# The front of a two-block transformer kernel: other queues, other order of weights, single tiles, dummy products

## The chip, the cores and the metric

The kernel runs on one core of a Trainium2 chip. The metric is the device time of one execution in microseconds (us); lower is better. A core has five engines that run side by side, each in program order: TensorE (matrix products and transposes, PE in the rows; its weight loads are PEld), VectorE (DVE), ScalarE (ACT), GpSimd (POOL) and SyncE (SP), which only issues transfers here. They wait for one another on semaphores. Transfers issued on SyncE and on ScalarE go through two queues, onto the same 16 DMA engines.

## The reference, cut to what matters

Input: x of 2 x 1024 x 128, in float32. Two residual blocks follow.

```
x = x + attention(layernorm(x))     # one head of width 128, full 1024 x 1024 softmax, per batch
x = x + ffn(layernorm(x))           # two layers of: token shift, q/k/v of 8 heads of 64,
                                    # rotary tables, windows of 64 tokens (own and one back),
                                    # wo, residual; then layernorm, gated GELU of width 341, w2, residual
```

In the first block q and k are `h @ W.T + b`, turned by a table: `q = q*t + rotate(q)*t`. The kernel multiplies the rotation into the weights once, so that each projection needs one product and one multiplication with the table. Scores are built from a high and a low part of each factor: `hi*hi + hi*lo + lo*hi`, where the high part is the value rounded by a copy and the low part is what is left. The weights of the second block (wqkv, and w1 with the norm's gain) are split in the same way.

## The kernel before, in words

The 2048 tokens are 16 tiles of 128 (`T = 16`, eight to a batch). Four tiles make a group (`GT = 4`, four groups).

Front, `build` from line 375 on: SyncE issues the loads in a fixed order (lines 379 to 389): first half of batch 0, second half of batch 0, first half of the rope table, batch 1, second rope half, masks and scales (`mid`), w1, the rotary tables (`xpos`), wqkv, wo, w2. ScalarE issues `pack` (attention weights, biases and the rotation, 321 KB) and the identity (`eye_z`). TensorE multiplies the rotation into two weights and transposes the third (lines 1782 to 1785, the setup), and ScalarE copies the result to `waT`.

VectorE makes the statistics of the first two groups, tile by tile; GpSimd takes the inverse root (`first_rstd`, line 338 is the helper that issues it); VectorE normalises four tiles of a group (`normalise(n)`, line 1144), TensorE transposes them (`transposes(n, bank)`, line 1791), ScalarE copies them out, and TensorE makes keys, queries and values (`projection`, line 1797; `values_out`, line 1803). VectorE applies bias and table (`keys`, `queries`), ScalarE rounds to the high part (`high`, line 756), and the low part is left to GpSimd (`low`, line 503) or, for group 1's keys and group 0's queries, to VectorE (lines 1189 and 1191). Groups 2 and 3 go through the same steps later, between the tiles of the attention.

Attention runs as a software pipeline: `attend(astep)` calls `astep(0)` to `astep(9)` on every engine, and after that follows a list of steps written out by hand. In `astep(j)` TensorE makes the scores of tile j-1 (`run_S`), the transposes of a group when j is 4 or 5, the transposes of the exponentials of tile j-2 (`run_T`) and the product with the values for tile j-3 (`run_AV`). VectorE takes the residual of tile j-4 (`run_x1`), then the maximum of tile j-1 (`run_mx`), and at j = 2 and 3 `normalise(2)` and `normalise(3)`, at j = 3 followed by the sum that makes `b1` (line 1246). Before TensorE transposes group 2 it waits for `s_b1`, since both use one bank. ScalarE copies the transposed exponentials (`run_Tc`), takes the exponentials (`run_ex`, line 774), and at j = 2, 3 and 4 makes the high parts of wqkv for layer 0, wqkv for layer 1 and w1.

GpSimd's list at the front: three memsets (counted by `s_zero`), three inverse roots, the low part of group 0's keys, the low part of group 1's queries, the gain products `w1g` for both layers (line 622), two copies of the mask, the identity in bf16, three low parts of wqkv for each layer (`weights_low`, line 524), the low parts of w1 (`up_low`), and then tables and token rows.

Of the kernel before, what the change touches and what calls it, by code (L numbers as in the profile page):

```python
# [23 lines left out]
ALU = mybir.AluOpType  # L24
ACT = mybir.ActivationFunctionType
AX = mybir.AxisListType

P = 128
B, N, D = 2, 1024, 128
TB = N // P  # L30
T = B * TB
DEPTH = 2
# [9 lines left out]
GT = R  # L42
# [101 lines left out]
def build(nc, d, out):  # L144
    ctx = ExitStack()
    with ctx:
# [3 lines left out]
        def sem(name):  # L150
            return ctx.enter_context(nc.semaphore(name))
# [14 lines left out]
        eye = eye_z[:, 1:1 + P]  # L166
# [88 lines left out]


        s_x = [sem(f"s_x{n}") for n in range(3)]
        s_eye, s_pack, s_mid, s_w1, s_xpos, s_wqkv, s_w2 = (sem("s_" + n) for n in "eye pack mid w1 xpos wqkv w2".split())
        s_rope = [sem(f"s_rope{n}") for n in range(2)]

        s_zero = sem("s_zero")
# [99 lines left out]
        def need(eng, s, v):  # L361

            if v > waited.get((eng.engine, s.name), 0):
                eng.wait_ge(s, v)
                waited[eng.engine, s.name] = v

        def group(g):
            return slice(g * GT * P, (g + 1) * GT * P)
# [8 lines left out]
        def _(sp):  # L377
            x0 = d["x"][0].rearrange("(t p) d -> p t d", p=P)
            sp.dma_start(x_in[:, 0:GT, :], x0[:, 0:GT, :]).then_inc(s_x[0], 16)
            sp.dma_start(x_in[:, GT:TB, :], x0[:, GT:TB, :]).then_inc(s_x[1], 16)  # L380
            sp.dma_start(rope[:, 0:N // 2], d["rope"][:, 0:N // 2]).then_inc(s_rope[0], 16)
            sp.dma_start(x_in[:, TB:T, :], d["x"][1].rearrange("(t p) d -> p t d", p=P)).then_inc(s_x[2], 16)
            sp.dma_start(rope[:, N // 2:N], d["rope"][:, N // 2:N]).then_inc(s_rope[1], 16)
            sp.dma_start(mid[:, :], d["mid"]).then_inc(s_mid, 16)
            sp.dma_start(w1[:, :, :, :], d["w1"]).then_inc(s_w1, 16)
            sp.dma_start(xpos[:, :, :, :], d["xpos"]).then_inc(s_xpos, 16)
            sp.dma_start(wqkv[:, :, :], d["wqkv"]).then_inc(s_wqkv, 16)
            sp.dma_start(wo[:, :, :, :], d["wo"]).then_inc(s_w2, 16)
            sp.dma_start(w2[:, :, :, :], d["w2"]).then_inc(s_w2, 16)

# [103 lines left out]
        def _(gp):  # L494
# [5 lines left out]
            def low(n, o, full, high, ready, done):  # L500

                need(gp, ready, n)
                gp.tensor_tensor(o, full, high.bitcast(F32), ALU.subtract).then_inc(done, 1)
# [17 lines left out]
            def weights_low(l, n):  # L521

                cols = slice(n * INNER, (n + 1) * INNER)
                gp.tensor_tensor(wqkv_l[:, l, cols], wqkv[:, l, cols], wqkv_h[:, l, cols].bitcast(F32), ALU.subtract).then_inc(s_wl, 1)
# [89 lines left out]
            first_rstd(1, slice(GT, TB))  # L614
            first_rstd(2, slice(TB, T))
            low(1, kTl[:, group(0)], kT32[:, 0, :], kTh[:, group(0)], s_kh, s_kl[0])
            gp.wait_ge(s_kl[1], 1)
            low(2, ql[:, group(1)], qT32[:, 1, :], qh[:, group(1)], s_qh, s_ql[1])
            gp.wait_ge(s_mid, 16)
            gp.wait_ge(s_w1, 16)  # L620
            for l in range(DEPTH):
# [6 lines left out]
            for l in range(DEPTH):  # L628
                gp.wait_ge(s_wh, l + 1)
                for n in range(3):  # L630
                    weights_low(l, n)
            gp.wait_ge(s_wh, DEPTH + 1)
            up_low(0, 0)
            up_low(0, 1)
# [104 lines left out]

        @block.scalar  # L740
        def _(act):
            act.dma_start(pack[:, :], d["pack"]).then_inc(s_pack, 16)
            act.dma_start(eye_z[:, :], d["eye"]).then_inc(s_eye, 16)
            act.wait_ge(s_wpe, 1)
# [33 lines left out]
            def astep(j):  # L778
                if j in (4, 5):
                    transposed(j - 2, 7)  # L780
                if has(j, 2):
                    run_Tc(j - 2)
                if has(j, 1):
                    run_ex(j - 1)
                if j == 2:
                    high(1, qT32, qh, s_aq, s_qh)
                if j in (5, 6):
                    high(j - 3, kT32, kTh, s_ak, s_kh)
                if j in (7, 8):
                    high(j - 5, qT32, qh, s_aq, s_qh)  # L790
                if j in (2, 3):
                    need(act, s_wqkv, 16)
                    act.activation(wqkv_h[:, j - 2], wqkv[:, j - 2], ACT.Copy).then_inc(s_wh, 1)
                if j == 4:
                    act.wait_ge(s_wg, DEPTH)
                    act.activation(w1_h[:], w1g[:], ACT.Copy).then_inc(s_wh, 1)

# [328 lines left out]
        def _(dve):  # L1126
# [12 lines left out]
            def normalise(n):  # L1139

                need(dve, s_axT, n - 1)
                for k in range(GT):
                    t = n * GT + k
                    last = dve.tensor_scalar(xn[n][:, k * D:(k + 1) * D], x_in[:, t, :], mv[:, t, 0:1], rstd[:, t:t + 1],
                                             ALU.subtract, ALU.mult)
                last.then_inc(s_xn, 1)

            def keys(n, bank):

# [627 lines left out]
        @block.tensor  # L1777
        def _(pe):

            pe.wait_ge(s_pack, 16)  # L1780
            for a in range(2):
                pe.matmul(ps[:, 0, a * P:(a + 1) * P], wa[:, a, :], turn, start=True, stop=True)
# [3 lines left out]

            def transposes(n, bank):

                need(pe, s_xn, n + 1)
                for k in range(GT):  # L1790
                    last = pe.transpose(ps[:, bank, k * P:(k + 1) * P], xn[n][:, k * D:(k + 1) * D], eye[:, :])
                last.then_inc(s_axT, 1)

# [5 lines left out]
            def values_out(n, bank):  # L1799
# [3 lines left out]
                    last = pe.matmul(ps[:, bank, k * P:(k + 1) * P], xnT[:, n % 2, k * P:(k + 1) * P], waT[:, 2, :], start=True, stop=True)  # L1803
                last.then_inc(s_apv, 1)

            transposes(0, 2)
            transposes(1, 3)
            pe.wait_ge(s_waT, 1)
# [836 lines left out]
```

## Time and profile before

| what | value |
|---|---|
| time, median of 3 runs | 413.62 us (412.03 to 413.75) |
| time of the profiled execution | 413.62 us |
| its span, first to last instruction | 411.8 us |
| TensorE busy over the span | 397.8 us, 97% |
| TensorE weight loads | 353.3 us, 86% |
| VectorE, ScalarE, GpSimd busy | 331.2, 323.0, 301.4 us |
| chain that ended last, TensorE's share | 89% |

Of the chain, ScalarE and transfers hold 3% each, VectorE 2%, GpSimd 1%. The profiled execution lies at the median of the runs; 1.8 us of its time lie outside the span. Times in the rows count from the start of the span. The share of busy time is a mean over the whole kernel; a change of the front is read from the front's own stretches.

### The profile page before, as it was taken

The page shows a single profiled execution, that of the slowest core. Times are in us where ns is not written, and L with a number is a line of the kernel's source. Part 1 is how long each engine was busy: PE and PEld are TensorE (multiplying, and loading weights), DVE is VectorE, ACT ScalarE, POOL GpSimd, SP SyncE. Part 2 cuts the span into 40 slices and gives each one's busy share as a digit, 9 for nine tenths or more (in the row PEclk, how much of TensorE's full clock was granted, in tenths as well). Part 3 has the DMA queues.
Part 4 walks back from the last instruction along what each step waited for, and adds up shares of the span by engine and source line. Part 5 has one row for each costly group of instructions (what it writes and reads, how often), then busy time and mean ns, then how long its engine had stood idle before and what let it go on. Part 6 is the DMA issues. An engine that isn't in the chain of part 4 may idle for free.

```text
span 411.8 us, 12213 instructions
## 1 busy us (share of the span) xinstructions
PE 397.8 (97%) x4489; PEld 353.3 (86%) x4489; DVE 331.2 (80%) x862; ACT 323.0 (78%) x693; POOL 301.4 (73%) x334
## 2 busy tenths in 40 slices
PE   3999979999999999999999999999999999999997
PEld 3688878888998988999989898989898999989887
DVE  5685656998788877988888889888989888887765
ACT  2287544587687679989898998989898989898953
POOL 2249875978396876997877878788888888889331
PEclk9999998999999999999999999999999999999999
DMA  8800001001312011111111211211222122211111
GB/s 264 356 8 0 2 10 38 9 8 42 68 38 64 20 30 40 40 43 39 42 40 40 45 41 43 44 42 41 53 45 51 40 47 47 48 42 45 40 29 40
DMA packets 29843, 20.86 MB, mean 51 GB/s; under 512 B 20326, under 2 KB 24550, under 8 KB 29528
## 3 DMA queue, kind: packets, MB, share of 16 engines
q1 hardware_dynamic: 29496, 19.69, 19.0%
q8 instruction: 36, 0.59, 0.6%
q10 hardware_dynamic: 288, 0.39, 0.3%
q14 instruction: 23, 0.19, 0.2%
HBM read 6.43 MB, written 1.05 MB: 18 GB/s over the span
## 4 chain that ended last, share of the span: by engine, by line
PE 89%; ACT 3%; DMA 3%; DVE 2%; SPq 1%; issue 1%; POOL 1%; ACTq 0%; POOLq 0%; DVEq 0%
PE ps L320 10%; PE ps L322 9%; PE ps L321 9%; PE ps L1905 8%; PE ps L1929 7%; PE ps L1894 7%; PE ps L1979 6%; PE ps L1839 5%; PE ps L1987 3%; PE ps L2007 3%; PE ps L2025 3%; PE ps L1921 3%; PE ps L1946 3%; PE ps L1832 3%; PE ps L1888 3%; PE ps L1797 2%
## 5 line engine op out<-in xcount | busy, mean ns | idle before, releaser
L802 ACT ACTIVATE arena<-ps,arena,yy 128x128 f32<-128x128 f32 x256 | 93.5, 469 | 14.7 <-DVE arena L1270 14.4
L338 POOL TENSOR_TENSOR yy<-mm,minus_half 128x17 f32<-128x17 f32 (+2 forms) x36 | 100.1, 2781 | 3.0
L1265 DVE TENSOR_REDUCE arena<-ps 128x4 f32<-128x512 f32 x64 | 43.2, 678 | 12.7 <-PE ps L1894 12.4
L1252 DVE TENSOR_TENSOR arena<-ps,xtab 128x512 f32<-128x512 f32 x64 | 43.8, 684 | 7.2 <-PE ps L322 6.2
L557 POOL TENSOR_TENSOR arena<-arena 128x512 f32<-128x512 f32 x32 | 41.0, 1282 | 6.6 <-DVE arena L1255 6.3
L562 POOL TENSOR_TENSOR arena<-arena 128x512 f32<-128x512 f32 x32 | 40.9, 1278 | 5.2 <-DVE arena L1255 5.1
L1255 DVE TENSOR_TENSOR arena<-ps,xtab 128x512 f32<-128x512 f32 x64 | 43.5, 680 | 0.0
L320 PE MATMUL ps<-wqkv_h,qh 128*128 128x512 f32 x96 | 43.1, 449 | 0.0
L1404 DVE TENSOR_REDUCE mm<-arena 128x16 f32<-128x1024 f32 x32 | 38.7, 1209 | 0.4 <-ACT arena L886 0.2
L1905 PEld LDWEIGHTS ps<-arena 128*64 128x64 f32 x1024 | 32.6, 137 | 6.5 <-issue 5.7
L322 PE MATMUL ps<-wqkv_h,ql 128*128 128x512 f32 x96 | 38.0, 396 | 0.0
L321 PE MATMUL ps<-wqkv_l,qh 128*128 128x512 f32 x96 | 37.8, 393 | 0.0
L1905 PE MATMUL ps<-arena 128*64 128x65 f32 x1024 | 37.3, 225 | 0.4 <-DMA arena<-arena 0.4
L540 POOL TENSOR_TENSOR arena<-arena,yy 128x512 f32<-128x512 f32 x32 | 33.5, 1046 | 3.1 <-POOL yy L338 2.9
L1929 PE MATMUL ps<-wo,arena 128*128 128x128 f32 x256 | 34.3, 277 | 0.9 <-ACT arena L858 0.9
L1894 PE MATMUL ps<-arena 64*64 64x128 f32 x1024 | 33.4, 269 | 0.0
L1929 PEld LDWEIGHTS ps<-wo,arena 128*128 128x128 f32 x256 | 31.1, 191 | 1.6 <-issue 0.9
L1894 PEld LDWEIGHTS ps<-arena 64*64 64x64 f32 x1024 | 30.1, 133 | 2.3
L1839 PEld LDWEIGHTS ps<-arena 128*128 128x128 f32 x256 | 30.1, 192 | 1.4 <-issue 1.1
L1839 PE MATMUL ps<-arena 128*128 128x128 f32 x256 | 31.3, 275 | 0.0
L320 PE MATMUL ps<-kTh,w_h 128*114 128x256 f32 x96 | 29.3, 306 | 0.1
L1276 DVE SCALAR_TENSOR_TENSOR arena<-ps,b,arena 114x256 f32<-114x256 f32 (+1 forms) x48 | 21.7, 476 | 9.6 <-ACT arena L872 8.4
(142 smaller groups left out, 1098.3 us busy)
## 6 DMA issues: line engine op xcount, KB each, us to landing
arena<-arena SPq DMA_DIRECT2D x64, 130.0 KB, 2.3
arena<-in_wqkv SPq DMA_DIRECT2D x1, 1536.0 KB, 12.8
arena<-in_xpos SPq DMA_DIRECT2D x1, 1024.0 KB, 9.8
arena<-xs SPq DMA_DIRECT2D x32, 32.0 KB
out<-x_in SPq DMA_DIRECT2D x16, 64.0 KB, 1.6
arena<-xs SPq DMA_DIRECT2D x32, 31.8 KB
arena<-x2s SPq DMA_DIRECT2D x30, 32.0 KB
arena<-x2s SPq DMA_DIRECT2D x30, 31.8 KB
```

The source lines that it names most:

```text
L320: eng.matmul(o, hi, wh, start=start, stop=False)
L321: eng.matmul(o, hi, wl, start=False, stop=False)
L322: return eng.matmul(o, lo, wh, start=False, stop=stop)
L338: gp.tensor_tensor(y, x, minus_half[:, 0:x.shape[1]], ALU.pow).then_inc(done, 1)
L802: last = act.activation(pr[:, s % 2, b, c, :], ps[:, bank("sc", g)[b], c * P:(c + 1) * P], ACT.Exp, bias=nb[:, s, b * HP + c:b * HP + c + ...
L1252: dve.tensor_tensor(qk[:, r, a, :].rearrange("p (h c) -> p h c", h=H), ps[:, b, :].rearrange("p (h c) -> p h c", h=H), xtab[:, 2 * a, row: ...
L1255: return dve.tensor_tensor(halves(t2[:, a, :]), halves(ps[:, b, :])[:, :, ::-1, :], xtab[:, 2 * a + 1, row:row + 1, :].rearrange("p o (b c ...
L1265: return dve.tensor_reduce(out=mx[:, s, b * HP:(b + 1) * HP], in_=ps[:, bank("sc", g)[b], :].rearrange("p (c n) -> p c n", c=HP), axis=AX. ...
L1839: last = pe.matmul(ps[:, bank("AV", g), 0:P], paT[:, g % 2, c * P:(c + 1) * P], va[:, g // TB * TB + c, :], start=(c == 0), stop=(c == TB ...
L1894: last = pe.matmul(ps[W * w:W * (w + 1), bank("sc", g)[b], c * P:(c + 1) * P], qT[rows, s % 2, c, W * w:W * (w + 1)], kT[rows, c, s * P + ...
L1905: last = pe.matmul(ps[W * w:W * (w + 1), bank, c * (DH + 1):(c + 1) * (DH + 1)], prT[:, b, c, W * w:W * (w + 1)], v[:, s, h, :], start=Tru ...
L1929: last = pe.matmul(ps[:, bank("wo", g), 0:P], oT[:, s % 2, c, :], wo[:, g // T, c, :], start=c == 0, stop=c == HP - 1)
```

## The change

It has five parts, all ahead of the second block.

1. The second half of batch 0 is issued on ScalarE's queue, ahead of `pack` and the identity, and no longer on SyncE's.
2. wqkv is loaded in two transfers, one for each layer, each with a semaphore: layer 0 ahead of `xpos`, layer 1 behind it. ScalarE makes its high parts one step earlier, at j = 1 and 2, and that of w1 at j = 3.
3. `normalise` counts up its semaphore at every tile, and `transposes` waits for each tile by itself.
4. GpSimd makes the low part of group 1's queries behind layer 0's low weights.
5. TensorE makes seven products of zeros with zeros as soon as GpSimd's memsets are done, ahead of the setup, and two more between the setup and the first transposes. Nothing reads their results.

```
-            sp.dma_start(x_in[:, GT:TB, :], x0[:, GT:TB, :]).then_inc(s_x[1], 16)
...
+            sp.dma_start(wqkv[:, 0, :], d["wqkv"][:, 0, :]).then_inc(s_wqkv[0], 16)
             sp.dma_start(xpos[:, :, :, :], d["xpos"]).then_inc(s_xpos, 16)
-            sp.dma_start(wqkv[:, :, :], d["wqkv"]).then_inc(s_wqkv, 16)
+            sp.dma_start(wqkv[:, 1, :], d["wqkv"][:, 1, :]).then_inc(s_wqkv[1], 16)
...
             low(1, kTl[:, group(0)], kT32[:, 0, :], kTh[:, group(0)], s_kh, s_kl[0])
-            gp.wait_ge(s_kl[1], 1)
-            low(2, ql[:, group(1)], qT32[:, 1, :], qh[:, group(1)], s_qh, s_ql[1])
             gp.wait_ge(s_mid, 16)
             gp.wait_ge(s_w1, 16)
...
                 for n in range(3):
                     weights_low(l, n)
+                if l == 0:
+                    gp.wait_ge(s_kl[1], 1)
+                    low(2, ql[:, group(1)], qT32[:, 1, :], qh[:, group(1)], s_qh, s_ql[1])
...
+            act.dma_start(x_in[:, GT:TB, :], d["x"][0].rearrange("(t p) d -> p t d", p=P)[:, GT:TB, :]).then_inc(s_x[1], 16)
             act.dma_start(pack[:, :], d["pack"]).then_inc(s_pack, 16)
...
-                if j in (2, 3):
-                    need(act, s_wqkv, 16)
-                    act.activation(wqkv_h[:, j - 2], wqkv[:, j - 2], ACT.Copy).then_inc(s_wh, 1)
-                if j == 4:
+                if j in (1, 2):
+                    need(act, s_wqkv[j - 1], 16)
+                    act.activation(wqkv_h[:, j - 1], wqkv[:, j - 1], ACT.Copy).then_inc(s_wh, 1)
+                if j == 3:
                     act.wait_ge(s_wg, DEPTH)
                     act.activation(w1_h[:], w1g[:], ACT.Copy).then_inc(s_wh, 1)
...
-                    last = dve.tensor_scalar(xn[n][:, k * D:(k + 1) * D], x_in[:, t, :], mv[:, t, 0:1], rstd[:, t:t + 1],
-                                             ALU.subtract, ALU.mult)
-                last.then_inc(s_xn, 1)
+                    dve.tensor_scalar(xn[n][:, k * D:(k + 1) * D], x_in[:, t, :], mv[:, t, 0:1], rstd[:, t:t + 1],
+                                      ALU.subtract, ALU.mult).then_inc(s_xn, 1)
...
+            def warm(count):
+
+                for n in range(count):
+                    pe.matmul(ps[:, 7, 0:P], x2s[:, 0, :], x2s[:, 0, :], start=True, stop=True)
+
+            pe.wait_ge(s_zero, 3)
+            warm(7)
             pe.wait_ge(s_pack, 16)
...
-                need(pe, s_xn, n + 1)
                 for k in range(GT):
+                    need(pe, s_xn, GT * n + k + 1)
                     last = pe.transpose(ps[:, bank, k * P:(k + 1) * P], xn[n][:, k * D:(k + 1) * D], eye[:, :])
...
+            warm(2)
             transposes(0, 2)
             transposes(1, 3)
```

## Rows read from the trace of the kernel before

**Rows 1.** Stages: length, busy by engine (PE, PEld, DVE, ACT, POOL), clock, DMA.

```profile
9.76:14.00 4.24, 4.24 (x8) 2.22 (x9) 2.96 (x18) 1.58 (x3) 1.64 (x1) 1.00 1.04 434
30.08:59.70 29.62, 29.49 (x207) 25.67 (x205) 17.84 (x42) 17.76 (x25) 25.95 (x29) 1.00 0.01 2
59.70:61.90 2.20, 0.00 (x1) 0.00 (x0) 0.81 (x3) 0.37 (x2) 2.20 (x3) 0.97 0.14 30
61.90:65.20 3.30, 3.21 (x8) 2.59 (x9) 0.55 (x3) 0.28 (x1) 1.41 (x2) 0.50 0.13 26
```

**Rows 2.** The chain that ended last, projections at the front: start, length, what.

```profile
10.87 4.19 PE ps L1797 x6
...
16.85 0.86 PE ps L1797 x2
```

**Rows 3.** DMA issues, the two input halves: KB, us to landing.

```profile
x_in<-in_x SPq DMA_DIRECT2D x1, 256.0 KB, 4.0
...
x_in<-in_x SPq DMA_DIRECT2D x1, 256.0 KB, 4.5
```

**Rows 4.** Timeline of TensorE: start, length, instruction, idle before.

```profile
4.03 0.80 PE L1782 MATMUL ps<-arena 128*128 128x128 f32 x2 [4.03 <-DMA arena<-in_pack]
...
5.76 0.45 PE L1785 MATMUL ps<-eye_z,arena 128*128 128x128 f32 x1
...
17.34 0.59 PE L320 MATMUL ps<-kTh,qh 128*128 128x512 f32 x1
...
30.08 0.60 PE L1791 MATMUL ps<-eye_z,arena 128*128 128x128 f32 x4
```

**Rows 5.** Timeline of VectorE.

```profile
16.55 0.69 DVE L1191 TENSOR_TENSOR ql<-arena,qh 128x512 fp32r<-128x512 f32 x1
...
23.12 1.12 DVE L1144 TENSOR_SCALAR arena<-x_in,mv,rstd 128x128 f32<-128x128 f32 x4
...
26.47 1.42 DVE L1144 TENSOR_SCALAR arena<-x_in,mv,rstd 128x128 f32<-128x128 f32 x1
27.81 0.35 DVE L1144 TENSOR_SCALAR arena<-x_in,mv,rstd 128x128 f32<-128x128 f32 x1
28.08 0.79 DVE L1144 TENSOR_SCALAR arena<-x_in,mv,rstd 128x128 f32<-128x128 f32 x1
28.78 0.91 DVE L1144 TENSOR_SCALAR arena<-x_in,mv,rstd 128x128 f32<-128x128 f32 x1
29.61 0.15 DVE L1246 TENSOR_TENSOR b<-arena,ps 114x12 f32<-114x12 f32 x1
```

**Rows 6.** Timeline of GpSimd.

```profile
12.14 1.64 POOL L338 TENSOR_TENSOR rstd<-var,minus_half 128x8 f32<-128x8 f32 x1 [3.60 <-DVE var L1137]
...
26.53 1.28 POOL L503 TENSOR_TENSOR ql<-arena,qh 128x512 fp32r<-128x512 f32 x1 [10.97 <-ACT qh L756]
27.91 0.88 POOL L622 TENSOR_SCALAR arena<-arena 128x684 f32<-128x684 f32 x1
28.77 0.84 POOL L622 TENSOR_SCALAR arena<-arena 128x684 f32<-128x684 f32 x1
...
30.94 7.46 POOL L524 TENSOR_TENSOR wqkv_l<-arena,wqkv_h 128x512 fp32r<-128x512 f32 x6
```

**Rows 7.** Timelines of GpSimd and VectorE, a collision in the second block.

```profile
80.49 1.27 POOL L557 TENSOR_TENSOR arena<-arena 128x512 f32<-128x512 f32 x1
...
80.82 0.96 DVE L1270 SCALAR_TENSOR_TENSOR arena<-arena,yy 128x4 f32<-128x4 f32 x1
```

**Rows 8.** Timeline of ScalarE.

```profile
21.66 0.19 ACT L774 ACTIVATION_READ_ACCUMULATOR arena<-ps,nbias 128x1 f32 x1
...
23.75 1.03 ACT L768 ACTIVATE arena<-ps 128x1024 f32<-128x1024 f32 x1 [1.89 <-PE ps L1832]
...
26.27 1.49 ACT L793 ACTIVATE wqkv_h<-arena 128x1536 fp32r<-128x1536 f32 x1
...
28.55 1.12 ACT L774 ACTIVATE arena<-ps,nbias 128x1024 f32<-128x1024 f32 x1
```

## What the change does to the time: the prediction

> **What bounds the kernel now.** I read the busy time by stages first, then the chain of waits, then the timelines of the engines around the edits. The stage from 30.08 to 59.70 us shows the bound: TensorE is busy for 29.49 of 29.62 us and VectorE, ScalarE and GpSimd for 17.8 to 26 [rows 1]. From 30 us on, then, a shift of TensorE's work reaches the end one for one, but for the 2.20 us at 59.70 in which it has nothing. All edits lie ahead of 34 us. There the timelines show two gates, and the reader is to see them: the first scores start at 17.34 us [rows 4], right after VectorE's low part of the queries, which starts at 16.55 and takes 0.69 [rows 5]; and four transposes at 30.08 [rows 4] wait in the code for b1, which VectorE writes at 29.61, behind the four tiles of normalise(3) [rows 5]. I call the distance in time from the first gate s, and from the second D; the forecast is their sum.
>
> **The input's second half on ScalarE's queue.** It landed 4.5 us after an issue that came right behind that of the first half, which landed 4.0 us after its own [rows 3], so near 5.7 us; VectorE was working through the first half's four statistics, aggregates and variance until then and waited for it nowhere. Its gain is nothing. What it costs: pack, first in that queue till now, landed at 4.03 us, where the first setup product starts [rows 4]. Now it stands second, as the second half did in SyncE's queue, and is 65 KB larger: I estimate 6.0 us. The first input half now shares its time with 256 KB of equally small rows in place of pack: 0 to 0.3 us later. A rule of the Trainium skill bears on it (DMA: Bandwidth & Descriptors, Issuing engines are not separate DMA queues): transfers of all queues interleave on the same engines, and another issuer only saves issue time. By that rule the edit is worth nothing by itself, as by the rows; the trace agrees in so far as pack and the first half, from two queues at one time, landed at 4.03 and 4.7 us.
>
> **Dummies and single tiles.** The column of the granted clock says 1.00 until 14 us, but three projections take 4.19 us there and one takes 0.86 later [rows 2]: the lower of the two levels (1.2 GHz) at first, then 2.4 GHz. TensorE had worked 4.24 us without a break before that [rows 1]. Seven dummies start near 1.3 us, when GpSimd's three memsets are done. At the lower level each takes some 0.43: the 4.19 are two projections of 1.67 and one of 0.86, and a dummy has a quarter of the columns. They end near 4.4 us, before pack: hidden. Were they as long as the setup product's 0.80 [rows 4], they would end at 6.9 and put all that follows on TensorE 0.9 later. [...]
>
> **GpSimd's order at the front.** VectorE's low parts wait for high parts, and these for keys and queries, which can't start before the last variance, about 12.0 (GpSimd's inverse root starts on it at 12.14 and takes 1.64, to 13.8 [rows 6]). So GpSimd's low(1), 1.28 as its like at 26.53 [rows 6], holds 13.8 to 15.1. VectorE would have kTl ready to run at 14.2. Does GpSimd stop it? At 80.82 a VectorE operation with two inputs in SBUF, 128x4, takes 0.96 us and ends as GpSimd's 1.27 us addition from 80.49 does [rows 7]; normalise tiles show the same below. So kTl runs 15.1 to 15.8 and ql to 16.5: s = -0.85. But GpSimd, which used to stop at 15.55 for a wait of 11 us, now goes straight to two gain products of 0.88 [rows 6]. If one gets in ahead of ql, the scores start at 17.35; with the input 0.3 later, s = +0.35. Between these ends I take the middle: **s = -0.25**.
>
> **Weights by layer and their copies.** The transfers carry the same bytes, one issue more on SyncE and one less; the first layer's half now lands ahead of the tables, which GpSimd first reads at 43 us. ScalarE copies it right after its first exponential, which ends at 21.85 [rows 8], 1.49 us long [rows 8], into a wait of 1.89 us for transposes: hidden. In the next two steps it copies one tensor each, as before; only the step after them loses a copy, and there it stood idle anyway. No gain reaches TensorE.
>
> **What the early copy starts.** This is where I see the price. GpSimd made the low weights at 30.94 to 38.4, six operations in 7.46 us [rows 6], with no VectorE tile beside them. Now the first three start with the end of the first copy, 21.85 + 1.49 + 0.1 = 23.45 on the old clock (s moves all of it alike), and run at 1.24 each. At 23.12 VectorE normalises group 2: four tiles in 1.12 us with GpSimd idle; at 26.47 it did group 3 while GpSimd ran, and its tiles took 1.42, 0.35, 0.79 and 0.91, each stopped tile ending 0.08 after a GpSimd operation did [rows 5, 6]. Two tiles passed where GpSimd had a wait between operations, one where it had none. By that rule group 2's tiles end at 23.5, 24.8, 26.0 and 27.3; the maximum behind them ends at 28.5, just as ScalarE comes free for its exponential (28.55 [rows 8]). GpSimd now does low(2), 27.3 to 28.55, then the second layer's three. Group 3's tiles, from 28.5: two in the gap after low(2), one at 30.0, one at 31.3; b1 at 31.45 in place of 29.76. The transposes had 0.3 us of slack, so **D = +1.35**. Ends: 0 if two tiles pass in every gap (b1 near 30.0), +2.5 if one passes in each (32.5). Behind b1 VectorE's first residual and the maximum shift as well, but those had 0.66 us more room at ScalarE. Moving low(2) behind the weights costs nothing else: its result is next needed for the scores at 39.8.
>
> **Sum.** 413.62 (the profiled execution itself took that, which is the median too; 411.8 of it is the span) - 0.25 + 1.35 = 414.7 us.
>
> **The rivals.**
> Rival A, nothing stands in the way: tiles slip between GpSimd's operations and D is 0. For it: the first of the gaps at 26.5 to 29.7 let two tiles pass, and if group 2's tiles were done before the copy, group 3 would meet no more than it did before. Against it: at 23.45 two of group 2's tiles are still to come, and low(2), of the weights' own size, held a tile for 1.42 us. Time: 412.8 to 413.9.
> Rival B, GpSimd's stream locks VectorE out, slower: one tile per operation in every gap, in normalise(3), D = 2.5, and one gain product ahead of ql, s = +0.35: 416.5. It decides (over +2.07 us) from the point where the gap after low(2) lets one tile through and not two. For it: the tiles of 0.79 and 0.91, one to a gap [rows 5]. Against it: the gap at 27.81 stood before waits, as this one does.
> The Trainium skill states such a lock (SBUF — State Buffer, SBUF: two separate sides): a VectorE operation that needs the port pair shared with GpSimd, and a GpSimd operation, exclude each other for a whole instruction. By that rule every tile waits for a whole operation and B's 416.5 us is due; the trace agrees for the tiles of 1.42, 0.79 and 0.91 us and not for that of 0.35.
> Rival C, faster: the break at 59.70 and the slow stretch behind it give way. The granted clock was 0.50 from 61.90 to 65.20, where eight products filled 3.21 us [rows 1]; at 2.4 GHz they would take about 1.6 less. With s = -0.85 and D = 0 that is 411.2. For it: the whole chain ahead of the break shifts. Against it: nothing in the edits shortens the chain of query copy, GpSimd's low part, token row and transfer that makes the break.
>
> **Chances.** Forecast 0.48 (its own range 413.9 to 415.7), A 0.18, B 0.20, C 0.14. Within 0.5% (2.07 us, about what a measurement of this kernel tells from no change) lie forecast and A: same 0.66, faster 0.14, slower 0.20. The range leaves C out and the top of B: 412.3 to 416.6.
>
> **What would show it.** First scores within 16.5 to 17.7 us. Pack near 6 us, with the setup products behind it and slow. normalise(2) longer than 1.12 us while GpSimd makes low weights, tiles of 1.2 us ending with its operations; b1 near 31 and a gap on TensorE ahead of the transposes that follow the fourth group of scores. Then the same distances up to 59.7. Wrong would make it: tiles of 0.3 us beside low weights (then A), a gain over 1 us already at the first scores, or a change in the break near 60 us.

## The result, and the profile after

The changed kernel takes **415.6 us** (median of 15 runs, 413.55 to 418.33) where the kernel before, timed beside it, takes 413.68 (15 runs, 411.65 to 414.51). The ratio of the two is 1.0077, with a 95% interval of 1.0056 to 1.0097, which is 2.3 to 4.0 us: by this ratio slower by more than the 0.5% that the prediction set as its bound. The medians alone differ by 1.9, which is 0.46%. The profiled execution of the changed kernel took 416.7 us and its span 414.9, against 413.62 and 411.8 before, so the two profiles differ by 3.1 us, and it is these 3.1 us that the rows below account for. They hold for this execution: the 15 runs lie in four groups, of 413.55 to 414.37 (four runs), 415.34 to 415.6 (four), 416.49 to 417.19 (four) and 418.24 to 418.33 (three), and only this one, of the third group, was traced.

Stages of the changed kernel (columns as in [rows 1]): the gap ahead of the four transposes, what follows it, the stretch up to where the old 59.70 stood, and the stretch behind the late break.

```profile
7.70:11.00 3.30, 3.06 (x14) 2.68 (x14) 3.16 (x17) 1.15 (x3) 0.48 (x1) 0.50 1.05 405
...
29.14:32.02 2.88, 0.00 (x1) 0.01 (x1) 2.88 (x5) 0.75 (x1) 2.88 (x4) 0.92 0.00 0
32.02:34.95 2.93, 2.93 (x13) 2.93 (x14) 2.03 (x6) 0.67 (x2) 0.65 (x1) 0.50 0.00 0
34.95:59.70 24.75, 24.75 (x169) 21.33 (x169) 14.45 (x34) 13.21 (x20) 12.91 (x14) 1.00 0.00 1
...
65.90:69.20 3.30, 3.30 (x10) 2.49 (x9) 1.50 (x4) 0.25 (x2) 0.44 (x1) 0.52 0.13 28
```

TensorE has nothing for 2.88 us, in which VectorE and GpSimd are both busy throughout. Then it works 2.93 us without a break at a granted clock of 0.50, which is 1.2 GHz, and only then at 2.4 GHz. At 59 us it is still at work where it stood idle before; its break comes later and is as long (2.28 us), and a slow stretch stands behind it, as in [rows 1]. So this execution has three stretches at half clock, at 7.70, at 32.02 and at 65.90, and its mean granted clock over the span is 0.988; the kernel before has one, and 0.996. That mean is on record for every run: in 7 of the changed kernel's 15 (414.15 to 415.6 us) it is 0.995 to 1.00, which leaves room for one such stretch at most.

DMA issues of the changed kernel (queue, KB, us to landing): the two input halves, pack, the identity.

```profile
x_in<-in_x SPq DMA_DIRECT2D x1, 256.0 KB, 3.6
x_in<-in_x ACTq DMA_DIRECT2D x1, 256.0 KB, 4.0
...
arena<-in_pack ACTq DMA_DIRECT2D x1, 321.0 KB, 5.5
...
eye_z<-in_eye ACTq DMA_DIRECT2D x1, 64.5 KB, 6.2
```

Timeline of TensorE (beside [rows 4]).

```profile
6.75 0.49 PE L1791 MATMUL ps<-arena 128*128 128x128 f32 x2 [2.25 <-DMA arena<-in_pack]
8.07 0.47 PE L1794 MATMUL ps<-eye_z,arena 128*128 128x128 f32 x1 [0.24 <-DMA eye_z<-in_eye]
...
16.37 0.47 PE L321 MATMUL ps<-kTh,qh 128*128 128x512 f32 x1
...
32.02 1.12 PE L1800 MATMUL ps<-eye_z,arena 128*128 128x128 f32 x4 [2.88 <-DVE b L1248]
```

Timeline of VectorE (beside [rows 5]). Of the two groups of four tiles some tiles are also shown singly, from narrower windows.

```profile
14.56 1.11 DVE L1191 TENSOR_TENSOR kTl<-arena,kTh 128x512 fp32r<-128x512 f32 x1
15.59 0.68 DVE L1193 TENSOR_TENSOR ql<-arena,qh 128x512 fp32r<-128x512 f32 x1
...
22.02 4.05 DVE L1147 TENSOR_SCALAR arena<-x_in,mv,rstd 128x128 f32<-128x128 f32 x4
...
24.76 1.32 DVE L1147 TENSOR_SCALAR arena<-x_in,mv,rstd 128x128 f32<-128x128 f32 x1
...
27.31 4.57 DVE L1147 TENSOR_SCALAR arena<-x_in,mv,rstd 128x128 f32<-128x128 f32 x4
...
30.95 0.94 DVE L1147 TENSOR_SCALAR arena<-x_in,mv,rstd 128x128 f32<-128x128 f32 x1
31.81 0.15 DVE L1248 TENSOR_TENSOR b<-arena,ps 114x12 f32<-114x12 f32 x1
```

Timeline of GpSimd (beside [rows 6]).

```profile
15.23 2.50 POOL L621 TENSOR_SCALAR arena<-arena 128x684 f32<-128x684 f32 x2
22.22 3.77 POOL L525 TENSOR_TENSOR wqkv_l<-arena,wqkv_h 128x512 fp32r<-128x512 f32 x3 [3.13 <-ACT wqkv_h L796]
25.96 1.27 POOL L504 TENSOR_TENSOR ql<-arena,qh 128x512 fp32r<-128x512 f32 x1
27.19 3.75 POOL L525 TENSOR_TENSOR wqkv_l<-arena,wqkv_h 128x512 fp32r<-128x512 f32 x3
30.90 1.77 POOL L529 TENSOR_TENSOR w_l<-arena,w_h 128x342 fp32r<-128x342 f32 x2
```

Timeline of ScalarE: the two copies of layer weights, and that of the up-projection's.

```profile
20.66 1.48 ACT L796 ACTIVATE wqkv_h<-arena 128x1536 fp32r<-128x1536 f32 x1
...
25.16 1.49 ACT L796 ACTIVATE wqkv_h<-arena 128x1536 fp32r<-128x1536 f32 x1
...
28.54 1.35 ACT L799 ACTIVATE w_h<-arena 128x1368 fp32r<-128x1368 f32 x1
```

Read side by side, the timelines of VectorE and GpSimd show where the time went. From 22.22 to 30.94 GpSimd runs seven operations without a wait, and of VectorE's eight normalise tiles only the first (22.02) and the last (30.95) start outside that stretch. Four tiles that took 1.12 us now take 4.05; the next four, 3.2 us long before, take 4.57. The tile of 24.76 ends at 26.08, 0.1 after GpSimd's third operation; the last, 30.95 + 0.94 = 31.89, ends 0.1 after the first of two further operations of 0.89 each does. The b1 sum stands behind the eighth tile and the transposes behind the b1 sum, which the chain that ended last repeats:

```profile
22.02 4.05 DVE arena L1147 x4
26.08 1.14 DVE nmax L1211
...
27.31 4.57 DVE arena L1147 x4
31.89 0.09 DVE b L1248
...
32.02 1.12 PE ps L1800 x4
33.13 1.71 PE ps L1842 x8
34.84 0.98 PE ps L1806 x2
```

**The sum of the 3.1 us.** First scores at 16.37 for 17.34: -0.97. From them to the four transposes 15.65 us (32.02 - 16.37) for 12.74 (30.08 - 17.34): +2.91. From the transposes to the values behind them 3.63 us (they start at 35.65) for 2.57 (32.65), with the clock at 0.50: +1.06. Together +3.00; the end of the span is 3.1 later.

### The profile page after: what moved, and what is told of

It is laid out like the page before. It is cut to its first block, busy times and chain, and to the rows that moved or that the text cites. A ratio compares the mean times of both kernels' runs of the same rounds, so it can differ in the third digit from the quotient of the medians.

```text
span 414.9 us, 12250 instructions
## 1 busy us (share of the span) xinstructions
PE 401.0 (97%) x4507; PEld 357.2 (86%) x4507; DVE 336.0 (81%) x862; ACT 323.3 (78%) x693; POOL 302.8 (73%) x334
## 4 chain that ended last, share of the span: by engine, by line
PE 88%; DVE 4%; DMA 3%; SPq 1%; ACT 1%; issue 1%; POOL 0%; ACTq 0%; DVEq 0%; POOLq 0%
PE ps L321 10%; PE ps L323 9%; PE ps L322 9%; PE ps L1915 8%; PE ps L1939 7%; PE ps L1904 7%; PE ps L1989 6%; PE ps L1849 5%; PE ps L1997 3%; PE ps L2017 3%; PE ps L2035 3%; PE ps L1956 3%; PE ps L1931 3%; PE ps L1842 3%; PE ps L1898 3%; DVE arena L1147 2%
## 5 line engine op out<-in xcount | busy, mean ns | idle before, releaser
L805 ACT ACTIVATE arena<-ps,arena,yy 128x128 f32<-128x128 f32 x256 | 93.7, 469 | 14.7 <-DVE arena L1272 14.4
L1267 DVE TENSOR_REDUCE arena<-ps 128x4 f32<-128x512 f32 x64 | 43.3, 679 | 12.7 <-PE ps L1904 12.5
```

The costliest lines, as they stand in the source:

```text
L805: last = act.activation(pr[:, s % 2, b, c, :], ps[:, bank("sc", g)[b], c * P:(c + 1) * P], ACT.Exp, bias=nb[:, s, b * HP + c:b * HP + c + ...
L1267: return dve.tensor_reduce(out=mx[:, s, b * HP:(b + 1) * HP], in_=ps[:, bank("sc", g)[b], :].rearrange("p (c n) -> p c n", c=HP), axis=AX. ...
```

## The experiments

The theory was that the low weights, started early by ScalarE's early copies, hold VectorE's tiles and through them b1. The rivals were that the front (late pack, dummies, transfers) costs the time, that TensorE's clock does by itself, or that the copies take ScalarE's own time. The runs came in three sets, each with the kernel before beside it: copies late, order alone, b1 first and odd tiles (before: 412.09 us), front alone, low weights held, pack first and mended (412.27), half pieces, no dummies and bias later (412.19). Each ratio is against the kernel before of its own set.

**Copies back in their old steps.** The changed kernel with

```
-                if j in (1, 2):
-                    need(act, s_wqkv[j - 1], 16)
-                    act.activation(wqkv_h[:, j - 1], wqkv[:, j - 1], ...)
-                if j == 3:
+                if j in (2, 3):
+                    need(act, s_wqkv[j - 2], 16)
+                    act.activation(wqkv_h[:, j - 2], wqkv[:, j - 2], ...)
+                if j == 4:
```

> The changed kernel, with ScalarE's three high-part copies back one step later (wqkv at j = 2 and 3, w1 at j = 4); all else stays. Lock theory (GpSimd's low weights stop VectorE's normalise tiles, b1 comes late, TensorE breaks off for 2.9 us and its clock falls): low weights start near 26.9 us, behind normalise(2) and (3), which take 1.12 us each; b1 near 27, the transposes behind the fourth scores near 29.1 instead of 32.0, first scores still near 16.4. Time 412.5 to 413.0, that is 0.7 to 1.2 under the kernel before. Rival (the loss comes from the front: pack and identity landing late, dummies, the clock at the lower level from 7.6 to 11 us): the time stays at 415 to 416.5.

Measured: 414.34 us, ratio 1.0052 (1.0029 to 1.0075). The timeline of VectorE:

```profile
23.07 1.11 DVE L1147 TENSOR_SCALAR arena<-x_in,mv,rstd 128x128 f32<-128x128 f32 x4
...
28.03 2.07 DVE L1147 TENSOR_SCALAR arena<-x_in,mv,rstd 128x128 f32<-128x128 f32 x4
```

The lock on the first four tiles is gone as the theory says (1.11 us for 4.05). On the second four it is not quite (2.07 for 4.57): GpSimd's low weights start at 28.68, amid them and not behind them as I had expected. b1 is back at 30.02, and no gap stands ahead of the transposes. The time didn't fall as far as expected: first scores came at 17.42 here and TensorE's clock was at 0.50 from 22.6 to 26.0; that these two hold the rest of the loss is argued and not shown. The loss is 0.52% where the changed kernel's is 0.77%, with intervals that overlap; the expected time was missed.

**Order alone.** The kernel before with only the weights by layer, the early copies and low(2) behind the first layer's low weights; input queue, dummies and tiles as they were.

```
+            sp.dma_start(wqkv[:, 0, :], d["wqkv"][:, 0, :]).then_inc(s_wqkv[0], 16)
...
-            gp.wait_ge(s_kl[1], 1)
-            low(2, ql[:, group(1)], qT32[:, 1, :], qh[:, group(1)], s_qh, s_ql[1])
...
+                if l == 0:
+                    gp.wait_ge(s_kl[1], 1)
+                    low(2, ql[:, group(1)], qT32[:, 1, :], qh[:, group(1)], s_qh, s_ql[1])
...
-                if j in (2, 3):
+                if j in (1, 2):
```

> The kernel before, with only wqkv in two loads, the copies one step earlier and GpSimd's low part of group 1's queries behind layer 0's low weights; the input half, the single tiles and the dummies stay as before. Lock theory: normalise(2) and (3) take 4 to 4.6 us each, b1 2 to 3 us late; besides, GpSimd's gain products now meet VectorE's low parts kTl and ql, first scores 17.4 to 18.8. Time 416 to 418.5. Rival (loss from the front edits): 413.2 to 413.9, no change.

Measured: 416.49 us, ratio 1.0095 (1.0071 to 1.0119). The timeline of VectorE, and the stage behind the gap:

```profile
23.07 4.04 DVE L1147 TENSOR_SCALAR arena<-x_in,mv,rstd 128x128 f32<-128x128 f32 x4
...
28.35 4.57 DVE L1147 TENSOR_SCALAR arena<-x_in,mv,rstd 128x128 f32<-128x128 f32 x4
...
32.84 0.15 DVE L1249 TENSOR_TENSOR b<-arena,ps 114x12 f32<-114x12 f32 x1
```

```profile
33.80:37.10 3.30, 3.30 (x12) 2.27 (x10) 1.45 (x4) 2.35 (x3) 0.00 (x0) 0.50 0.00 0
```

These parts alone make the whole loss, with the same groups of 4.04 and 4.57 us, the same gap and the same fall of the clock behind it. At the first scores they cost 0.08 us (17.42).

**Front alone.** The kernel before with the input half on ScalarE's queue, the nine dummies and the tiles handed over singly, and nothing of the order.

```
-            sp.dma_start(x_in[:, GT:TB, :], x0[:, GT:TB, :]).then_inc(s_x[1], 16)
+            act.dma_start(x_in[:, GT:TB, :], ...[:, GT:TB, :]).then_inc(s_x[1], 16)
...
+            pe.wait_ge(s_zero, 3)
+            warm(7)
...
+                    need(pe, s_xn, GT * n + k + 1)
```

> The kernel before, with only the input half on ScalarE's queue, the tiles handed over singly and the nine dummies; wqkv, the copies and GpSimd's order stay as before. Theory of two losses: first scores 16.4 to 17.6 by the clock of the run, normalise(3) 3.2 us as before, b1 at its old distance, no gap. Time from 0.9 under to 1.0 over the kernel before. Rival (the front edits carry the loss): 2 to 3 over.

Measured: 412.7 us, ratio 1.0012 (0.9993 to 1.0030). First scores start at 16.49, the transposes at 29.60. The front parts are harmless and, as far as the time shows, worth nothing: of the 0.85 us gained at the first scores 0.48 is left at the transposes.

**b1 ahead of the tiles.** The changed kernel, with VectorE's b1 sum moved from behind normalise(3) to ahead of it.

```
+                if j == 3:
+                    dve.wait_ge(s_mid, 16)
+                    dve.wait_ge(s_bpe, 1)
+                    dve.tensor_tensor(b1[:]..., b1_in, ps[0:HK, 7, 0:DEPTH * 2 * HC], ALU.add)...
                 normalise(3)
```

> The changed kernel, with VectorE's sum b1 ahead of normalise(3) instead of behind it. Lock theory with b1 as the gate: normalise(3) still takes 4.6 us, b1 near 27.4, the transposes near 29.1; then the first residual, still behind normalise(3), comes near 32.4 and holds the second value product by some 0.8 us. The clock does not fall there. Time 413.2 to 414.0. Rival (loss from the front): 415 to 416.5. If b1 is not the gate but the residual or maximum behind it: 415 as well, with the gap one step later.

Measured: 413.62 us, ratio 1.0025 (1.0007 to 1.0043). The timelines of VectorE and TensorE:

```profile
28.35 0.17 DVE L1239 TENSOR_TENSOR b<-arena,ps 114x12 f32<-114x12 f32 x1
28.43 4.51 DVE L1147 TENSOR_SCALAR arena<-x_in,mv,rstd 128x128 f32<-128x128 f32 x4
```

```profile
30.48 0.60 PE L1800 MATMUL ps<-eye_z,arena 128*128 128x128 f32 x4
...
33.45 2.05 PE L1849 MATMUL ps<-arena 128*128 128x128 f32 x16 [0.45 <-DVE x_in L1202]
```

The tiles are stopped as before, 4.51 us, but nothing urgent stands behind them: the transposes follow the fourth scores at once and the clock stays up. Later TensorE waits 0.45 us for the residual that stands behind the same tiles. So it is the position of b1 behind stopped tiles that makes the gap, not the stop as such.

**Low weights held.** The changed kernel, its low weights waiting for the last normalise tile.

```
+            gp.wait_ge(s_xn, T)
             (the loop over weights_low)
```

> The changed kernel, with one wait more on GpSimd: layer 0's low weights begin only when normalise(3) has handed over its last tile (ScalarE's copies stay early). Lock theory: normalise(2) and (3) 1.12 us each, b1 26.5 to 28, no gap of TensorE ahead of the transposes, no fall of the clock behind it; first scores as in the changed kernel, 16.4 to 17.6 by the clock. Time 0.5 over to 1.0 under the kernel before, some 2 to 3 us under the changed kernel. Rival (the loss lies in the early copies on ScalarE, not in GpSimd): as the changed kernel, with the gap in place.

Measured: 413.29 us, ratio 1.0010 (0.9989 to 1.0030). The timelines of VectorE and GpSimd:

```profile
22.27 1.11 DVE L1148 TENSOR_SCALAR arena<-x_in,mv,rstd 128x128 f32<-128x128 f32 x4
...
27.04 1.10 DVE L1148 TENSOR_SCALAR arena<-x_in,mv,rstd 128x128 f32<-128x128 f32 x4
```

```profile
28.23 3.76 POOL L525 TENSOR_TENSOR wqkv_l<-arena,wqkv_h 128x512 fp32r<-128x512 f32 x3 [8.89 <-DVE arena L1148]
```

ScalarE's early copies are still there; with GpSimd out of the way the eight tiles take 2.21 us and the loss is gone. That clears the copies and leaves GpSimd's low weights.

**Half pieces.** The changed kernel with each low-weight operation of 512 columns cut into two of 256.

```
+                for a in range(2):
+                    cols = slice(n * INNER + a * INNER // 2, n * INNER + (a + 1) * INNER // 2)
+                    last = gp.tensor_tensor(wqkv_l[:, l, cols], ...)
```

> The changed kernel, with each low-weight operation on GpSimd cut into two of 256 columns (twelve instead of six, the same elements); all else stays. If a stopped tile passes between two GpSimd operations, one to a gap, its wait halves: normalise(2) 2.0 to 2.6 us instead of 4.05, normalise(3) 2.4 to 3.0 instead of 4.57, b1 near 28 to 28.7, the transposes at 29.0 to 29.6 with no gap over 0.5 us and no fall of the clock behind it. Time 1.5 to 3 us under the changed kernel, within 1 of the kernel before. Rival (GpSimd holds VectorE off for as long as its stream lasts, or by its share of busy time): both stay at 4 us and more, time as the changed kernel.

Measured: 413.73 us, ratio 1.0031 (1.0015 to 1.0047). The timelines of VectorE and GpSimd:

```profile
23.08 2.40 DVE L1149 TENSOR_SCALAR arena<-x_in,mv,rstd 128x128 f32<-128x128 f32 x4
...
28.00 2.88 DVE L1149 TENSOR_SCALAR arena<-x_in,mv,rstd 128x128 f32<-128x128 f32 x4
```

```profile
23.27 4.20 POOL L526 TENSOR_TENSOR wqkv_l<-arena,wqkv_h 128x256 fp32r<-128x256 f32 x6 [3.14 <-ACT wqkv_h L798]
```

GpSimd does the same work in operations of 0.70 us instead of 1.26, and four tiles take 2.40 for 4.05 and 2.88 for 4.57. The wait of a tile goes with the length of one GpSimd operation and not with its bytes: one tile per operation.

**Odd tiles.** The changed kernel with each tile of normalise(2) and (3) cut into 127 columns and 1, to see whether an odd row length keeps VectorE off what it shares with GpSimd.

```
+                    for lo, hi in ((0, D),) if n < 2 else ((0, D - 1), (D - 1, D)):
+                        last = dve.tensor_scalar(xn[n][:, k * D + lo:k * D + hi], x_in[:, t, lo:hi], ...)
```

> The changed kernel, with each tile of normalise(2) and (3) written as 127 columns and 1 column, two instructions, an odd row length that should keep VectorE off the port it shares with GpSimd. Lock theory with the port as the cause: tiles of 0.2 to 0.4 us beside low weights of 1.25, normalise(3) under 1.8 us, b1 near 27.5, transposes near 29.1. Time 412.5 to 413.2. If VectorE is stopped by GpSimd in another way (any operand in SBUF): normalise(3) stays at 4.5 or more, time 415 to 417. Rival (loss from the front): tiles quick, time 415 to 416.5.

Measured: 417.2 us, ratio 1.0093 (1.0056 to 1.0129). The timeline of VectorE:

```profile
22.72 4.22 DVE L1148 TENSOR_SCALAR arena<-x_in,mv,rstd 128x127 f32<-128x127 f32 x8
...
28.17 4.94 DVE L1148 TENSOR_SCALAR arena<-x_in,mv,rstd 128x127 f32<-128x127 f32 x8
```

My assumption fell: tiles of 127 columns are stopped just as those of 128 are. Which property of the operation decides stays open. The eight runs lie far apart, three at 413.55 to 413.78 us and five at 417.11 to 418.2; the profile is of one of the five.

**Pack first.** The changed kernel with the second input half back on SyncE's queue (one line moved).

> The changed kernel, with the second input half back on SyncE's queue behind the first, so that pack is first on ScalarE's queue again; all else stays. Theory (two separate losses: the late pack makes TensorE the gate of the first scores where the clock is at the lower level; the lock on the normalise tiles makes b1 late): pack near 4.0 us, setup done by 7, first scores 16.5 to 17.0 in every run where the changed kernel had 16.4 to 17.5; b1 still 2 to 3 us late, transposes behind the fourth scores near 32 to 33. Time 0.3 to 1.0 us under the changed kernel, still 2 to 3 over the kernel before. Rival (the front edits carry the loss): within 0.5 of the kernel before. Rival (the late pack costs nothing, as VectorE is the gate): equal to the changed kernel.

Measured: 416.56 us, ratio 1.0095 (1.0071 to 1.0119); first scores at 16.24, transposes at 32.04. Setup starts earlier, at 4.42 for 6.75, but the first scores move by 0.13 and the transposes not at all: behind the gap the late pack costs nothing that shows. The expected gain did not come.

**No dummies.** The changed kernel without its nine dummy products.

```
-            warm(7)
...
-            warm(2)
```

> The changed kernel without the nine dummies. Theory: with pack late, setup runs at the lower level from 6.7 to 9.2, first scores 16.6 to 17.2 in every run, against 16.4 or 17.5 by the run; the record of the clock loses its early rise and fall. Gap and late b1 stay. Time within 0.7 of the changed kernel (the dummies are worth nothing on the mean). If the dummies were a gain: 1 us or more over the changed kernel; if they were a loss: 1 or more under it.

Measured: 417.13 us, ratio 1.0102 (1.0078 to 1.0127). First scores start at 17.96, later than expected: by the lengths of its products TensorE's clock rose only near 14.4 us, and the six projections of the front took 4.56 us. The gap and the fall behind it are the same. In this profile the dummies are worth 1.6 us at the first scores; in the time some 1 us by the middles of two intervals that overlap (1.0102 and 1.0077).

**Everything mended.** The changed kernel with pack first, low weights held, and copies at steps 1, 4 and 5.

```
+            sp.dma_start(x_in[:, GT:TB, :], x0[:, GT:TB, :]).then_inc(s_x[1], 16)
...
+            gp.wait_ge(s_xn, T)
...
+                if j in (1, 4):
+                    need(act, s_wqkv[j // 4], 16)
+                    act.activation(wqkv_h[:, j // 4], wqkv[:, j // 4], ...)
```

> A mended version: the changed kernel with pack first, GpSimd's low weights held until normalise(3) is done, and ScalarE's copies at j = 1 (layer 0), 4 (layer 1) and 5 (w1), out of the stretch from 24 to 31 us in which ScalarE's chain held TensorE. Theory: first scores 16.5 to 17.0, transposes behind the fourth scores 29.0 to 29.5, the group's copy on ScalarE right behind them; time 0.6 to 1.4 us under the kernel before. If one loss were still unnamed: at the kernel before or over it.

Measured: 412.42 us, ratio 0.9996 (0.9978 to 1.0013). First scores at 16.27, tiles of 1.11 us for four, transposes at 29.49. It beats the changed kernel and is equal to the kernel before, so the expected gain of 0.6 to 1.4 us is missed. Two of its stages show why the profile alone would mislead:

```profile
22.70:26.00 3.30, 3.30 (x12) 2.37 (x11) 1.44 (x3) 2.51 (x4) 0.00 (x0) 0.50 0.01 2
...
61.00:64.30 3.30, 3.26 (x15) 2.68 (x16) 1.88 (x5) 0.65 (x3) 1.41 (x2) 1.00 0.14 31
```

At 22.70 to 26.00, where the kernel before ran at 2.4 GHz, the clock is at 0.50: of the 1.07 us won at the first scores 0.59 reaches the transposes. Behind the break, where the profile of before has 0.50 [rows 1], it is at 1.00 here. From TensorE's first product behind the break to the end it is 348.66 us here (61.04 to 409.7) and 349.81 in the kernel before (61.99 to 411.8): that makes 1.15 of the other 1.5 us by which this span is shorter. It goes with none of the edits: the break is followed by the full clock in order alone, front alone, low weights held, no dummies and this kernel, and by half of it in all the others, the kernel before included.

**Bias products later.** The mended kernel with its 24 bias products one step later (j == 3 for j == 2), as a way around the stretch at 22.70.

> The mended version, with TensorE's 24 narrow bias products moved from behind the second scores to behind the third (j = 3 instead of 2), where TensorE waited for the second exponential. Theory: the transposes of the first exponential start near 20.4 instead of 21.6, the second's near 24 to 24.5, the transposes behind the fourth scores 0.5 to 1.0 us earlier than in the mended version; time 0.5 to 1.5 us under the kernel before, ratio 0.996 to 0.999. If ScalarE's or VectorE's chain is the gate there: no change against the mended version, ratio 0.999 to 1.000. If b1 becomes late again: over it.

Measured: 413.85 us, ratio 1.0028 (1.0006 to 1.0050). Transposes at 29.52: no gain. The mean granted clock is 0.991 to 0.996 in the six runs of 412.75 to 413.26 us and 0.988 in each of the six of 414.44 to 415.5, so TensorE's clock goes with this spread; what sets it is open.

From the profile of each kernel, the distance in us from the first scores to the four transposes, and whether a gap stands ahead of them:

```
                    first scores  transposes  distance  gap
before                     17.34       30.08     12.74  no
changed kernel             16.37       32.02     15.65  2.88
order alone                17.42       33.05     15.63  2.35
pack first                 16.24       32.04     15.80  2.41
no dummies                 17.96       33.60     15.64  2.86
odd tiles                  17.07       33.24     16.17  2.59
half pieces                17.42       31.01     13.59  0.16
copies late                17.42       30.91     13.49  no
mended, bias later   16.27,16.30 29.49,29.52     13.22  no
front alone                16.49       29.60     13.11  no
b1 first                   17.41       30.48     13.07  no
low weights held           16.63       29.69     13.06  no
```

Whatever else changes, the distance is 15.6 to 16.2 with early, whole low weights ahead of b1, and 12.7 to 13.6 without. Of the seven kernels between 13.0 and 13.6, six have in their profiles a slow stretch near 22 to 26 us that the profile of before has not (bias later has none either). Three of the kernels with a gap have it too (order alone, pack first, odd tiles). Their gaps are shorter, 2.35 to 2.59 us for 2.86 and 2.88, and their distances are not less: there the slow stretch is hidden in the wait for b1.

## Why the prediction was right, and where it was wrong

**The mechanism and its place were right.** Early low weights stop the normalise tiles, b1 comes late, and TensorE has a gap ahead of the transposes behind the fourth scores: order alone, low weights held and b1 first show each link. The time, 415.6, is 0.9 over the forecast of 414.7 and inside the range. But the likeliest case, within 0.5%, is not the one that came. The profiled execution, to which the terms belong, is 2.0 over the forecast: D came out 1.56 larger, the clock's 1.06 wasn't in the sum, and s came out 0.72 better, so by luck in s a part of the error was hidden.

**The step that failed is the size of D**, +1.35, and in it the rule for the gap after low(2). Measured from the first scores it is +2.91, beyond the end of +2.5 that I gave to one tile in each gap. Group 2's tiles were as forecast: their end, 27.3 on the old clock, came at 26.07 + 0.97 = 27.04. Group 3's were not. I let two tiles pass in the gap after low(2), as two had passed at 27.81 [rows 5], and argued that this gap stood before waits too. It does in the code, but ScalarE's second copy had ended at 26.65 (25.16 + 1.49), so the wait was already met when low(2) ended: GpSimd's next operation starts at 27.19, 0.12 ahead of VectorE's first tile at 27.31. There was no gap to pass through, and the first tile took 1.25 us to the end of that operation. Whether two tiles would pass in a real wait was thus not tried. I also ended GpSimd's stream with the second layer's weights; the up-projection's low part, next in the code and ready since its copy's end at 29.89, held the eighth tile from 30.95 to 31.89.

**Left out altogether: what the gap does to the clock.** I priced the gap as idle time only. Behind 2.88 us of idling TensorE ran at 0.50 to 34.95, +1.06 us. A run whose mean granted clock leaves room for one such stretch can't hold all three of this profile, so the 1.06 need not be in each. In the profiles the fall stands at this place in all five kernels with a gap of over 2 us (the changed kernel, order alone, odd tiles, pack first, no dummies) and in none of the others.

**s came out a little beyond its better end**, -0.97 for -0.25 (ends -0.85 and +0.35; with the 0.1 us that lies between ql's end and the first scores before, the better end should have read -0.75). Most of the path was as told: low(1) stretched kTl to 1.11 us, and ql ended at 16.27. It was luck that low(1) started at 13.84, where I had put the end of GpSimd's inverse root (13.8): the root had ended at 13.42, and GpSimd waited 0.42 us more for ScalarE's high part of the keys, which hang on TensorE's projections. In copies late low(1) starts at 14.88, after 1.59 us of that wait. From the start of VectorE's first keys to the first scores it is 4.08 to 4.10 us in all seven profiled kernels with the late pack and the dummies, and the keys start at 12.28 to 13.34. So it was TensorE's work ahead of the keys that set s. First scores came at 16.37 to 17.42 in these kernels, s from -0.97 to +0.08, and at 17.41 or 17.42 where the setup's first products took 0.79 to 0.80 us (copies late, b1 first, half pieces) and not the 0.49 of this profile. The end of +0.35 came in none: no gain product got in ahead of ql; GpSimd's two, 1.70 us before (27.91 to 29.61, [rows 6]), took 2.50 and so were held up themselves.

**Input half.** The gain of nothing holds. Pack came at 6.75 and not near 6.0, and the identity behind it held the setup until 8.07; the first half landed in 3.6 us, sooner and not later. Pack first shows that none of this is seen in the time. **Dummies** stayed hidden. The setup's first products were quick, not slow as I had said (0.49 us for 0.80 [rows 4]), but behind the waits for pack and the identity the clock was 0.50 again, from 7.70 to 11.00. **Weights by layer, copies, low(2):** hidden on their own engines, as priced.

**The rivals.** B named what happened in normalise(3), one tile per operation, and that its 416.5 is near the profiled 416.7 is in part luck: it reached it with s = +0.35 where the true sum has -0.97 and the clock's +1.06. The rule I quoted from the Trainium skill (SBUF — State Buffer, SBUF: two separate sides) speaks for B: it is an exclusive lock, held for a whole instruction. This case's tiles of 1.25 to 1.32 us, and the halving by half pieces, agree; I had set one tile of 0.35 us [rows 5] against it and was wrong to. A is refuted by the tiles themselves. C's slow stretch behind the break does go away in some profiles, also in kernels that are slower, but not in that of the changed kernel.

For odd tiles, the Trainium skill (VectorE: DVE Perf Modes, What auto-detection actually checks) gives as a condition of the two-port mode that the outermost dimensions are both even or equal. Rows of 127 on both sides are equal, so by that rule the mode stays; the 4.22 us for four agree.

**Open:** why the clock falls near 22 to 26 us in the profiles of nine of the 13 kernels, with early low weights and without, and not in those of the kernel before, the changed kernel, no dummies and bias later. Open too is what spreads the runs of one kernel. In the kernel before, which in the second set took 411.3 to 412.3 or 413.2 to 414.1, it is not the number of slow stretches: the mean granted clock is 0.996 in all 29 of these runs. One execution of each kernel was traced, so whether the tiles are stopped in the changed kernel's four quickest runs, too, is not shown.

## What to carry to other kernels

Before work is started earlier on GpSimd, list VectorE's operations in the stretch where it will land and count one stopped tile per GpSimd operation, with a free passage only where GpSimd will truly still be waiting: a wait in the code whose semaphore is already up is no gap. What is small and urgent (here a sum of 0.15 us) goes ahead of the tiles that may be stopped; that alone brought back most of the loss. A gap on TensorE can cost its length and the slow clock behind it, in the profiled execution 1.06 us on top of 2.88.

## What the runs showed that was not expected

- VectorE's wait beside GpSimd goes by operations, not by bytes: four tiles took 4.05 and 4.57 us beside operations of 1.26, and 2.40 and 2.88 beside twice as many of 0.70.
- A row length of 127 frees nothing: eight operations, 4.22 and 4.94 us.
- Half the clock came in four places: near 8 to 12 us (in seven of the ten profiled kernels with dummies and in no other), near 22 to 26 us (in nine of the 13 profiled kernels), behind the gap (in all five with one over 2 us), and behind the break near 60 us (in 8 of the 13). Spans of single profiles therefore differ by more than 1 us for reasons that are not the edit's (1.15 behind the break, mended against before).
- Moving one transfer to another queue moved the lateness with it: pack took 5.5 us behind the input half on ScalarE's queue, while that half took 4.0 there and 4.5 on SyncE's [rows 3].
